# One wide GpSimd scale a super, a new order of the steps on three engines and split index loads in a GNN layer with residual layernorm

## What was changed

POOL scales a super by one instruction of 432 columns, behind all gathers of that turn, and counts tiles instead of whole groups. DVE's list begins with `total_sum`, `total_squares` (now of stage 7, so of the super of the iteration before) and `centre`; the split of x comes after them. PE begins with `sums`, and `fetch_xdst` moves in front of `hidden`. ACT copies messages first, places x[dst] before it squares, and copies the last one-hot at the end. At the start, index loads are cut where the row count is a multiple of 16, each next partition's first `dst` comes from a matmul with a shift matrix instead of a transfer of single elements, SP reads three offsets before the first edge rows and 21 after them, and it stores the third group behind them.

```diff
+    MORE = (WHOLE - P) // 16 * 16
...
-            eng.dma_start(ends_tm[0:WHOLE - P, i, 1, :], by_tile[P:WHOLE, :]).then_inc(done, 16)
+            eng.dma_start(ends_tm[0:MORE, i, 1, :], by_tile[P:P + MORE, :]).then_inc(done, 16)
+            eng.dma_start(ends_tm[MORE:WHOLE - P, i, 1, :], by_tile[P + MORE:WHOLE, :]).then_inc(done, 16)
...
-            sp.dma_start(dst_pm[PAD_P:EP, :], full[PAD_P:EP, :]).then_inc(dst_in, 16)
+            sp.dma_start(dst_pm[PAD_P:EK, :], full[PAD_P:EK, :]).then_inc(dst_in, 16)
+            sp.dma_start(dst_pm[EK:EP, :], full[EK:EP, :]).then_inc(dst_in, 16)
...
-            sp.wait_ge(pad_set, 3)
-            sp.dma_start(next_dst_i[0:EP, :], dst[EC:E].rearrange("(p t) -> p t", t=1)[0:(EP - 1) * EC + 1:EC, :],
-                         allow_slow_non_contiguous=True).then_inc(next_in, 16)
...
             def store_rows(g):
+                if g != 1:
+                    store_groups(g)
+
+            def store_groups(g):
                 for q in new_groups(g):
...
-                count = min(LOADED * SUPER, NB - b)
+                supers = 1 if g == 0 else LOADED - 1 if g == 1 else LOADED
+                count = min(supers * SUPER, NB - b)
...
-                if g % LOADED == 0:
+                if g == 1 or g % LOADED == 0:
                     load_firsts(g)
...
+                if g == 0:
+                    store_groups(1)
...
+            pool.memset(shift[:, :], 0.0).then_inc(const_base, 1)
...
+            pool.affine_select(out=shift[:, :], in_=shift[:, :], pattern=[[-1, P]], compare_op=ALU.not_equal,
+                               fill=1.0, base=-1, channel_multiplier=1).then_inc(consts, 1)
...
-            def scale_block(g, k):
...
-                y = by_node(ys, g, v)[:, m, :]
-                last = pool.tensor_tensor(y, y, rstd[0:n, v % SMALL, m].unsqueeze(2).broadcast_to([n, jj, D]), ALU.mult)
-                if k == blocks - 1:
-                    last.then_inc(normed, 1)
+            def scale(g):
+
+                n, blocks, jj = shape_of(g)
+                v, m = g % BODY, blocks * jj
+                pool.wait_ge(rstd_ready, g + 1)
+                y = by_node(ys, g, v)
+                pool.tensor_tensor(y, y, rstd[0:n, v % SMALL, 0:m].unsqueeze(2).broadcast_to([n, m, D]),
+                                   ALU.mult).then_inc(normed, 1)
+
+            def tiles_for(v):
+
+                return min(EC, GROUP * GROUPS_FIRST - (-v * GROUP * BODY_GROUPS // BODY))
...
             for g in range(NS):
-                until = min(EC, GROUP * groups_for(g + LEAD))
-                for t in range(gathered, until if g == 0 else gathered):
-                    gather_xsrc(t)
-                    gathered += 1
-                for k in range(shape_of(g)[1]):
-                    if gathered < until:
-                        gather_xsrc(gathered)
-                        gathered += 1
-                    if g < NS - LAST_SCALED:
-                        scale_block(g, k)
+                for gathered in range(gathered, tiles_for(g + LEAD)):
+                    gather_xsrc(gathered)
+                gathered = tiles_for(g + LEAD)
+                if g < NS - LAST_SCALED:
+                    scale(g)
...
+            pe.wait_ge(consts, 8)
+            pe.wait_ge(dst_floated, 1)
+            pe.matmul(bank[7][:, 0:1], shift[:, :], dst_rows[:, 0:1], start=True, stop=True).then_inc(next_shifted, 1)
...
-            walk(pe, ((2, turn_cat), (0, turn_onehots), (5, sums), (2, hidden), (0, turn_last_onehot), (1, fetch_xdst),
+            walk(pe, ((5, sums), (2, turn_cat), (0, turn_onehots), (1, fetch_xdst), (2, hidden), (0, turn_last_onehot),
                       (3, messages)))
...
-            walk(act, ((2, copy_cat), (4, copy_msg), (0, copy_onehots), (7, root), (6, square), (0, copy_last_onehot), (2, relu),
-                       (1, place_xdst)))
+            walk(act, ((4, copy_msg), (2, copy_cat), (0, copy_onehots), (7, root), (1, place_xdst), (6, square), (2, relu),
+                       (0, copy_last_onehot)))
...
-            note(dve.tensor_copy(next_dst[:, :], next_dst_i[:, :]))
...
+            note(dve.scalar_tensor_tensor(out=next_dst[:, :], in0=ident[:, P - 1:P], scalar=float(FAR), in1=bank[7][:, 0:1],
+                                          op0=ALU.mult, op1=ALU.add))
...
-            walk(dve, ((6, total_sum), (-1, less_high_x), (6, centre), (-1, less_middle_x),
-                       (4, less_high_msg), (-1, make_onehot), (7, invert), (7, scale_last), (4, less_middle_msg),
-                       (6, total_squares)), looped=False)
+            walk(dve, ((6, total_sum), (7, total_squares), (6, centre), (-1, less_high_x), (-1, less_middle_x),
+                       (4, less_high_msg), (-1, make_onehot), (7, invert), (7, scale_last), (4, less_middle_msg)), looped=False)
```

More of the change, by code:

```diff
@@ L486, in gnn_resnorm_kernel @@
         first_dst = sb("first_dst", [P, 1])
-        next_dst_i = sb("next_dst_i", [P, 1], I32)
+        shift = sb("shift", [P, P])
         next_dst = sb("next_dst", [P, 1])
@@ L548, in gnn_resnorm_kernel @@
         src_in = sem("src_in")
-        next_in = sem("next_in")
+        next_shifted = sem("next_shifted")
+        dst_floated = sem("dst_floated")
         early_attr_in = sem("early_attr_in")
@@ L822, in _ @@
             pool.iota(short_node_i[:, :], pattern=[[1, RJ], [RJ, RP]], base=0, channel_multiplier=0).then_inc(consts, 1)
+            pool.wait_ge(const_base, 2)
             pool.iota(reach_i[:, :], pattern=[[STEP, NG * BG // SUPER]], base=REACH - P, channel_multiplier=0).then_inc(consts, 1)
+            pool.affine_select(out=shift[:, :], in_=shift[:, :], pattern=[[-1, P]], compare_op=ALU.not_equal,
+                               fill=1.0, base=-1, channel_multiplier=1).then_inc(consts, 1)
             def gather_xsrc(t):
@@ L832, in gather_xsrc @@
                     ap=src_cols[:, t:t + 1], axis=0)).then_inc(xsrc_in[s], 16)
-            def scale_block(g, k):
+            def scale(g):
                 n, blocks, jj = shape_of(g)
-                v, m = g % BODY, slice(k * jj, (k + 1) * jj)
-                if k == 0:
-                    pool.wait_ge(rstd_ready, g + 1)
-                y = by_node(ys, g, v)[:, m, :]
-                last = pool.tensor_tensor(y, y, rstd[0:n, v % SMALL, m].unsqueeze(2).broadcast_to([n, jj, D]), ALU.mult)
-                if k == blocks - 1:
-                    last.then_inc(normed, 1)
+                v, m = g % BODY, blocks * jj
[5 more added lines that the diff above has]
+                return min(EC, GROUP * GROUPS_FIRST - (-v * GROUP * BODY_GROUPS // BODY))
             pool.wait_ge(src_placed, 1)
@@ L873, in _ @@
             turn_ends(0, src_turned)
+            pe.wait_ge(consts, 8)
+            pe.wait_ge(dst_floated, 1)
+            pe.matmul(bank[7][:, 0:1], shift[:, :], dst_rows[:, 0:1], start=True, stop=True).then_inc(next_shifted, 1)
             pe.wait_ge(holder_ready, 1)
             for i in range(NG):
+                if i == 1:
+                    turn_ends(1, dst_turned)
                 pe.matmul(bank[i][0:BG, 0:EC + 1], holder[:, i * BG:(i + 1) * BG], dst_rows[:, :],
                           start=True, stop=True).then_inc(rows_ready, 1)
-            turn_ends(1, dst_turned)
             pe.wait_ge(fell_ready, 1)
@@ L1000, in _ @@
             act.activation(warm[:, :], eps[:, :], ACT.Sqrt)
-            act.wait_ge(src_in, 48)
+            act.wait_ge(src_in, 64)
             load_attributes(act, 0, EARLY_GROUPS * GROUP, early_attr_in)
@@ L1077, in _ @@
             dve.memset(dst_pm[PAD_P:P, :], FAR).then_inc(pad_set, 1)
-            dve.memset(next_dst_i[:, :], FAR).then_inc(pad_set, 1)
             dve.memset(rows[:, WHOLE, D:D + DE], 0.0).then_inc(pad_set, 1)
@@ L1090, in _ @@
             note(dve.tensor_copy(ident_b[:, :], ident[:, :]))
-            dve.wait_ge(src_in, 48)
+            dve.wait_ge(src_in, 64)
             dve.tensor_copy(ends_rows[:, 0, 0, :], ends_tm[:, 0, 0, :])
@@ L1095, in _ @@
             dve.tensor_copy(src_cols[:, :], bank[5][:, 0:EC]).then_inc(src_placed, 1)
-            dve.wait_ge(dst_in, 48)
-            note(dve.tensor_copy(dst_rows[:, 0:EC], dst_pm[:, :]))
-            dve.wait_ge(next_in, 16)
-            note(dve.tensor_copy(next_dst[:, :], next_dst_i[:, :]))
+            dve.wait_ge(dst_in, 64)
+            dve.tensor_copy(dst_rows[:, 0:EC], dst_pm[:, :]).then_inc(dst_floated, 1)
+            dve.wait_ge(dst_floated, 1)
             note(dve.tensor_copy(first_dst[:, :], dst_rows[:, 0:1]))
             note(dve.memset(first_dst[0:1, :], -1.0))
+            dve.wait_ge(next_shifted, 1)
+            note(dve.scalar_tensor_tensor(out=next_dst[:, :], in0=ident[:, P - 1:P], scalar=float(FAR), in1=bank[7][:, 0:1],
+                                          op0=ALU.mult, op1=ALU.add))
             note(dve.tensor_scalar(past_next[:, :], bound_row[:, :], next_dst[:, 0:1], None, ALU.is_gt))
@@ L1106, in _ @@
```

(7 more changed lines are left out.)

## What the kernel has to compute

```
x_i, x_j = x[dst], x[src]
h   = relu(concat(x_i, x_j, edge_attr) @ W1 + b1)      # 128 -> 128
msg = h @ W2 + b2                                      # 128 -> 48
out = segment_sum(msg, dst, 100000)
result = layernorm(x + out, axis=-1, eps=1e-5)         # no scale, no shift
```

## The kernel as it stood

| | us |
|---|---|
| median of 3 runs | 438.09 |
| lowest, highest | 431.93, 440.96 |
| the profiled execution | 431.9 |
| its span, first to last instruction | 430.1 |
| between them: outside the span | 1.8 |

### Profiler output for the unedited kernel

One profiled execution on the slowest core, in us unless ns is written; L12 is line 12 of the kernel. 1 busy time (PEld: TensorE's weight loads), 2 busy tenths in 40 slices (PEclk: granted clock), 3 DMA queues, 4 the chain that ended last, 5 costly groups with the idle time before them and its releaser, 6 DMA issues.

```text
span 430.1 us, 18237 instructions
## 1 busy us (share of the span) xinstructions
PE 374.7 (87%) x6800; PEld 327.8 (76%) x6800; DVE 391.6 (91%) x1028; ACT 282.3 (66%) x791; POOL 322.0 (75%) x463
## 2 busy tenths in 40 slices
PE   1229799989989999999898999999999999999990
PEld 1117689878878888888787888888888888889880
DVE  4832799979989999999999999999999999999884
ACT  1015577857767777777676777777777777777762
POOL 3777757979778898898876889888898898833341
PEclk9999899999999999999999999999999999999995
DMA  3556878678879788778877677977877877765123
GB/s 73 129 91 118 158 140 171 138 174 167 196 150 187 165 176 192 159 169 177 188 145 170 150 153 164 211 150 173 179 170 172 172 159 199 150 153 155 49 84 103
DMA packets 165665, 66.39 MB, mean 154 GB/s; under 512 B 95275, under 2 KB 165616, under 8 KB 165616
## 3 DMA queue, kind: packets, MB, share of 16 engines
q1 hardware_dynamic: 154442, 59.62, 60.5%
q0 software_dynamic: 6272, 4.83, 9.1%
q10 hardware_dynamic: 4902, 1.38, 1.4%
HBM read 38.46 MB, written 27.33 MB: 153 GB/s over the span
## 4 chain that ended last, share of the span: by engine, by line
DVE 54%; issue 11%; PE 9%; DMA 8%; SPq 8%; POOL 7%; ACT 1%; DVEq 0%; ACTq 0%
DVE onehot L1193 10%; DVE x_rest L1199 9%; DVE x_low L1204 9%; DVE total L1160 7%; DVE sq_total L1211 7%; POOL rows L831 6%; DVE msg_rest L1176 4%; SPq L776 4%; DVE msg_low L1183 3%; DMA rows<-in_x_dram,src_cols 3%; DMA xs<-in_x_dram 3%; DVE rstd L1221 2%; DMA edge_table<-rows 2%; DVE ys L1169 2%; SPq L758 2%
## 5 line engine op out<-in xcount | busy, mean ns | idle before, releaser
L831 POOL DMA_INDIRECT rows<-in_x_dram,src_cols x196 | 200.5, 1023 | 41.7 <-issue 32.7
L841 POOL TENSOR_TENSOR ys<-ys,rstd 128x144 f32<-128x144 f32 x255 | 119.3, 482 | 57.2 <-DVE rstd L1221 54.6
L1022 ACT ACTIVATE onehot_t<-bank 128x384 bf16<-128x384 bf16 (+1 forms) x261 | 118.2, 495 | 32.4 <-PE bank L904 29.7
L904 PEld LDWEIGHTS bank<-ident_b,onehot 128*128 128x128 bf16 (+1 forms) x782 | 56.4, 100 | 53.8 <-issue 35.3
L983 PEld LDWEIGHTS bank<-w,hid_t 128*128 128x128 f32 x522 | 91.6, 189 | 0.5
L904 PE MATMUL bank<-ident_b,onehot 128*128 128x128 bf16 (+1 forms) x782 | 74.2, 223 | 18.3 <-DVE onehot L1193 16.8
L1193 DVE TENSOR_SCALAR onehot<-node_of,cat 128x384 bf16<-128x384 f16 x260 | 80.4, 362 | 8.0 <-DMA cat<-edge_table 7.9
L1010 ACT ACTIVATE cat_t<-bank 128x384 f32<-128x384 f32 (+1 forms) x88 | 42.8, 487 | 64.3 <-PE bank L898 64.3
L983 PE MATMUL bank<-w,hid_t 128*128 128x48 f32 x522 | 82.3, 239 | 0.0
L952 PE MATMUL bank<-cat_t,w 128*128 128x384 f32 (+1 forms) x176 | 79.3, 533 | 0.2 <-ACT cat_t L1010 0.2
L1199 DVE TENSOR_TENSOR x_rest<-xs 128x432 f32<-128x432 f32 (+1 forms) x88 | 62.4, 709 | 14.3 <-DMA xs<-in_x_dram 14.3
(11 more groups left out here) (101 smaller groups left out, 832.2 us busy)
## 6 DMA issues: line engine op xcount, KB each, us to landing
out_dram<-ys SPq DMA_DIRECT2D x43, 432.0 KB, 4.4
xs<-in_x_dram SPq DMA_DIRECT2D x82, 216.0 KB
cat<-edge_table SPq DMA_DIRECT2D x261, 40.5 KB
edge_table<-rows SPq DMA_DIRECT2D x65, 121.5 KB
rows<-in_x_dram,src_cols POOLq DMA_INDIRECT x196
rows<-in_edge_attr_dram SPq DMA_DIRECT2D x28, 96.0 KB
xs<-in_x_dram ACTq DMA_DIRECT2D x4, 216.0 KB
rows<-in_edge_attr_dram ACTq DMA_DIRECT2D x1, 384.0 KB, 5.1
```

Source lines behind the costliest of these rows:

```text
L831: pool.indirect_dma_start(rows[:, t, 0:D], None, x[:, :], bass.IndirectOffsetOnAxis(ap=src_cols[:, t:t + 1], axis=0)).then_inc(xsrc_in[s], 16)
L841: last = pool.tensor_tensor(y, y, rstd[0:n, v % SMALL, m].unsqueeze(2).broadcast_to([n, jj, D]), ALU.mult)
L904: last = pe.transpose(onehot_ps[k % 2][0:n, j * P:(j + 1) * P], onehot[:, v, k, j * n:(j + 1) * n], ident_b[:, :])
L1022: act.activation(onehot_t[0:n, v % SMALL, k, 0:jj * P], onehot_ps[k % 2][0:n, 0:jj * P], ACT.Copy).then_inc(onehot_t_ready, 1)
```

## Timing with the edit

New time over old: 0.9612, so faster.

The change makes the kernel faster: a median of 419.19 us in four runs (416.39 to 421.33) against 437.97 for the kernel before in its four runs (431.93 to 440.96), a ratio of 0.9612 [0.9491, 0.9733]. That is 18.8 us less, where the forecast had some 30 (408.0; range 399 to 427). The profiled execution took 421.33 us with a span of 419.6, before 431.9 and 430.1.

A forecast was written before the change was run, and what follows sets the result against it. DVE, held up by POOL's instructions, was taken as the bound, with PE's 4.02 us as the next floor. 431.9 - 2.4 - 29.5 + 2 + 3 = 405.0 us, plus 3 for the median: 408.0, range 399 to 427.

The forecast's parts named there:

- What bounds the kernel before: Middle: DVE sets the pace of 4.389 us an iteration, 0.58 of it held up by POOL's instructions.
- the 0.58: DVE in the middle: 4.389 us an iteration less 3.81 undisturbed, the time that POOL's instructions hold it up.
- One scale a super: POOL and DVE: one 432-column scale of 1.05 us fits beside 1.55 us of untouched DVE instructions; 0.1 us of waiting stays.
- DVE's, PE's and ACT's orders: Engine lists: DVE's puts untouched instructions beside the scale; PE's counts 0; ACT's 0.8 us of slack hides moved copies.
- No order makes it shorter: PE's list: 4.02 us when packed, the floor that the change can reach.
- The middle: 80 iterations going from 4.389 to 4.02 us: 29.5 us less, before charges.
- With a faster pace I charge 3 us for such waits: SP's supply: 3 us added for DVE's waits for x.
- Rival B: Middle: part of the contention stays or SP comes late, an iteration near 4.2 us, time 422; chance 0.20.
- Forecast A: Whole kernel: time of 400 to 414 us, with floors DVE 3.9, POOL 3.8, PE 4.02; chance 0.62.
- The start: Index loads at the beginning: cut as 64 + 3 rows they land earlier, 2.4 us less.
- 21 offsets follow before the second [...] so I count 0: SP at the start: edge rows some 2 us earlier from reading three offsets first, counted as 0 beyond the 2.4.
- Rivals C and D: Middle: new order makes a round of waits, 434, chance 0.12; or POOL's longer scale delays `less_high_x`, 470, chance 0.06.

The follow-up runs named there:

- x first alone: Kernel before the change, with SP issuing the x loads first in each turn and nothing else changed: 433.12 us, ratio 0.9897.
- the kernel with x first: Changed kernel, with SP issuing the x load in each turn before it stores groups and loads edge rows: 407.98 us, ratio 0.9372.

## Looking back

### Why the prediction was right, and where it fell short

*What bounds the kernel before*: right. With POOL's old order the pace is back at 4.41 us and the ratio at 1.0022, and with x first alone it stays at 4.44: DVE's standing behind POOL's instructions set it.

*One scale a super*: right in mechanism and size. 1.05 us was taken for the scale, 0.914 measured; 0.1 us of the 0.58 was to stay with DVE, and the one-hots keep 3 x 33 ns = 0.1. That the size came out was luck: the prediction didn't say where the 0.1 would stay, and had the one-hots near 307. The narrow scales, whose 1.20 was the upper bound, take 1.19 to 1.58 in the middle.

The mechanism stands beside a rule of the Trainium skill ("SBUF — State Buffer", section "Who interferes with whom"): a reduce never contends with GpSimd, while an instruction of VectorE with two SBUF inputs does, and the second of the two to issue is blocked for the whole of the other. The traces agree: 0.59 and 0.58 us for the reduces beside a scale, 1.76 instead of 0.61 for x_low in the kernel with three scales in a row. There x_low waited for the run of three and not for one of them. This isn't so in every turn: x_rest, begun among three scales at 273.14, took 0.75.

*DVE's, PE's and ACT's orders*: 0 was taken for PE and ACT, and their undoing changes nothing that the time can show. "No order makes it shorter" held for PE's list, but the new order makes a turn some 0.02 us longer. DVE's order was argued as part of the gain, since a scale had to fit beside three one-input instructions. It wasn't needed: the old order has two reduces there, and the scale is shorter than I took.

*The middle*: the term that failed is "With a faster pace I charge 3 us for such waits". The waits for x behind 50 us grew from 5.3 to 18.0 us, and taking them away by SP's order gives 407.98 instead of 419.19, 11.2 us. Spans say the same: 80 x (4.227 - 4.076) = 12.1 us, and -12.9 - 12.1 = -25.0, where the forecast for the middle was -24.5. (Of the 14.3 us before the change the prediction put 7.1 behind the reduce of super 0; it was 5.1, since two more short waits lie in front of that reduce.) The prediction had the place right ("each wait holds the x loads behind it") but read SP's idle 33.0 + 13.4 us as time to spare. What counts for x is not how much SP idles but what stands in front of one load: a wait for a store of the edge table to land, a read of offsets and three edge loads. POOL's part brings the wait for that store: alone in the kernel before it makes it 24.9 us from 140 to 380 us, instead of 7.0. Why the wait moves there from the gathers isn't shown; late gathers aren't the cause, since SP waits for them only 0.5 us in that stretch.

Rival B named this ("SP comes late", 422), and by the prediction's own signs it is B that came: waits for x of over 10 us, and an iteration near 4.2 us. Forecast A, which had 0.62, did not come; the time landed between A and B, nearer to B, and lies in the range only because the range reaches up to B.

*The start*: the 2.4 us of the index loads are right (first gather at 5.94, forecast near 6.0; 8.73 without the split). The term that failed is "21 offsets follow before the second [...] so I count 0". They cost 4.51 us on SP's queue with the second super's edge rows behind them, and the start became 1.3 us longer instead of 2.4 shorter.

Of the split, the Trainium skill ("DMA: Bandwidth & Descriptors", section "Why a DMA increments its semaphore by 16 and not by 1") says that a transfer is spread over the largest number of engines up to 16 that divides its outer size. The trace agrees: 64 + 3 rows take 1.48 us in the chain, 67 rows 5.04 in the kernel without the split.

*The end*: 0 was taken, +1.2 came, and 1.0 of it goes with PE's and ACT's old orders.

*Rivals C and D*: neither came. x_rest is at 610 ns, and with x in time PE is busy throughout, so there is no round of waits.

Left open: why reads of 24 offsets take 2.6 to 2.7 us in the middle of the changed kernel and near 1.9 in the kernel with x first, at the same lines. And the count (21 to 24) and the starting point of the second read were changed together, so which of the two costs the time wasn't tried. Nor is it shown why SP's wait moved from the gathers to the stores, or what lengthens the one-hots.

### What to carry to other kernels

Where an instruction of POOL and one of DVE hold one another up, ask which of DVE's steps aren't touched (here the reduces) and make POOL's work one instruction, short enough and ready early enough to lie beside those; the order of DVE's list matters less than POOL being in time. When the bound engine gets faster, follow each transfer that it consumes back to its queue and list what is issued in front of it: in the changed kernel SP waited 31 us of 240 and its x loads were late all the same, because the load with the nearest deadline stood behind the others in its turn. A repair of supply can be worth little as long as the other bound stands (433.12) and 11 us once it is gone, so try it again after each change.

### What the runs showed of the hardware that I had not expected

- SP's read of 21 offsets beginning at the fourth took 4.50 to 4.52 us in the six kernels that have it; 24 beginning at the first took 1.67 in the same place, 24 elsewhere 1.6 to 2.9, and three 1.12 to 1.16. The Trainium skill ("Runtime: NRT & Kernel Launch", section "Instruction fetch mechanics") has about 200 ns for each register of a bulk load into registers. An estimate by it is 4.2 us for 21, which comes near, and 4.8 for 24, which the runs contradict.
- Three scales of 144 columns in a row take 1.20 us where nothing is near, 1.19 while x_low stands waiting, and 1.58 where x_rest and x_low run among them; one of 432 takes 0.91 among gathers.
- The gathers became a little longer, 1,085 instead of 1,025 ns, and the one-hots take 340 instead of 307. Gathers alone don't explain that: with POOL's part alone, and with DVE's old order, the one-hots take 311 and 310 among as many gathers.
